# Layer 0 of a two-layer network: an own order of work for each engine

## The diff under test

The work of layer 0 is no longer one list. Each entry is put at a slot of the recurrence; every engine sorts the entries by slot, plus one slot for the kinds of work named in LATE for that engine, and within a slot by RANK. The three ternary stages write banks 3, 6 and 7 in place of bank 3 alone. The MLP steps stand at slots 12 to 28, in place of 6 to 28. The split of the weights w1, w3 and w2 into a high and a low part is done by ScalarE (high) and GpSimd (low), in place of GpSimd alone, and stands at other places. The group norm has four stages in place of three. Cut to its core (of the old order, only one line; the rest is in the functions above):

```diff
-                return (2 if v == "x1" else 6) + k
-            return 4 + k if v == "x1" else 3
+                return (2 if v == "x1" else 4) + k
+            return 4 + k
...
+        TERN_BANKS = (3, 6, 7)
         pj = lambda c, *js: [("proj", c, j) for j in js]
         low_at = lambda c, *js: [("low", c, j) for j in js]
         tr = lambda c, v, *ks: [("tr", c, v, k) for k in ks]
...
+        PROLOGUE = [("norm", 0, 0), ("norm", 0, 1)] + tr(0, "x1", 0, 1) + [("norm", 1, "stat")] + pj(0, 0) + [("cast",)] + pj(0, 1, 2, 7)
+        PROLOGUE += [("z", 0), ("norm", 1, "guess")] + pj(0, 3) + [("e1", 0), ("norm", 1, "newton")] + low_at(0, 3) + pj(0, 4)
+        PROLOGUE += [("sp", 0)] + low_at(0, 4) + [("norm", 1, 1)] + pj(0, 5, 6) + [("ternA", PIECES[0])]
+        PROLOGUE += [("ternA", PIECES[1]), ("tern", PIECES[0], 0)]
+
+        timed = []
+
+        def put(slot, *items):
+            timed.extend((slot, it) for it in items)
+
+        for i in range(N_GLA):
+            put(i, ("rep", i), ("upd", i), ("scan", i), ("read", i))
+        RED_SLOT = [6, 10, 14, 18, 22, 26, 30, 33]
+        for g in range(N_GLA // 4):
+            put(RED_SLOT[g], ("red", g))
+        for n, p in enumerate(PIECES):
+            if n:
+                put(n - 1, ("tern", p, 0))
+            put(n, ("tern", p, 1))
+            put(n + 1, ("tern", p, 2))
+            if n >= 2:
+                put(n - 2, ("ternA", p))
+
+        put(0, *low_at(0, 5, 6), *tr(1, "x1", 0))
+        put(1, *tr(1, "x1", 1))
+        put(2, *pj(1, 0))
+        put(3, *pj(1, 1))
+        put(4, *pj(1, 7, 2))
+        put(6, ("z", 1))
+        put(7, ("e1", 1))
+        put(8, ("sp", 1))
+        put(5, *pj(1, 3))
+        put(6, *pj(1, 4), *low_at(1, 3))
+        put(7, *pj(1, 5), *low_at(1, 4))
+        put(8, *pj(1, 6), *low_at(1, 5))
+        put(9, *low_at(1, 6), *tr(0, "xt", 0))
+        put(10, *tr(0, "xt", 1), *tr(1, "xt", 0))
+        put(11, *tr(1, "xt", 1))
+        SILU_SLOT = [8, 9, 10, 11]
         for c in range(NC):
             for pr in range(2):
...
+                put(SILU_SLOT[2 * c + pr], ("silug", c, pr))
+        FF_SLOT = [12, 13, 14, 15, 16, 17, 18, 19, 21, 22, 23, 24, 25, 26, 27, 28]
+        OUT_SLOT = [14, 15, 16, 17, 18, 19, 20, 21, 23, 24, 25, 26, 27, 28, 29, 30]
+        for s in FF:
+            put(FF_SLOT[s], ("in", s), ("hm", s))
+            put(OUT_SLOT[s], ("out", s))
+        put(22, ("ss", 0))
+        put(34, ("ss", 1))
+        W_SLOT = [29, 30, 30, 31, 31, 32]
+        for j in range(6):
+            put(W_SLOT[j], ("w", ("w1", "w3")[j // 3], j % 3))
+        W2_SLOT = [34, 34, 34]
+        for j in range(3):
+            put(W2_SLOT[j], ("w", "w2", j))
+        put(11, ("ot", 0, 0))
+        put(19, ("ot", 0, 1))
+        put(19, ("otok", 0, 0))
+        put(20, ("otok", 0, 1))
+        GN_SLOT = [22, 23, 24, 25]
+        for n in range(4):
+            put(GN_SLOT[n], ("gn", 0, n))
+        put(27, ("ot", 1, 0))
+        put(26, ("got", 0, 0))
+        put(27, ("got", 0, 1))
+        put(28, ("wo", 0, 0))
+        put(29, ("wo", 0, 1))
+        put(32, ("rms", 0, 0))
+        put(33, ("xat", 0, 0), ("xat", 0, 1))
+        put(33, ("ot", 1, 1))
+
+        SW_AT = 35
+        TAIL = [[("otok", 1, 0)], [("otok", 1, 1)], [("gn", 1, 0)], [("gn", 1, 1)], [("gn", 1, 2)], [("gn", 1, 3)], [("got", 1, 0)], [("got", 1, 1)],
                 [("wo", 1, 0)], [("wo", 1, 1)], [("rms", 1, 0)], [("xat", 1, 0)], [("xat", 1, 1)],
                 [("ln", 0, 1)], [("l1", 0, "x1", 0), ("l1", 0, "x1", 1)]]
-        TAIL_AT = [0, 0, 0, 2, 4, 4, 4, 4, 4, 4, 5, 5, 9, 10]
+        TAIL_AT = [0, 0, 0, 1, 2, 2, 3, 3, 4, 4, 4, 5, 5, 9, 10]
+        for x, at_ in zip(TAIL, TAIL_AT):
+            put(SW_AT + at_, *x)
+        SW_OUT = [2, 3, 4, 5, 6, 7, 8, 9, 10, 11, 12, 13]
         for i, s in enumerate(SWS):
...
+            put(SW_AT + i, ("in", s), ("hm", s), ("qkvw", i))
+            put(SW_AT + SW_OUT[i], ("out", s))
+        SWO_AT = [8, 8, 12]
+        put(SW_AT + SWO_AT[0], ("swout", 0))
+        put(SW_AT + SWO_AT[1], ("ln", 0, 0))
+        put(SW_AT + SWO_AT[2], ("l1", 0, "xt", 0), ("l1", 0, "xt", 1))
+
+        LATE = {"PE": {}, "ACT": {"hm": 1}, "POOL": {"hm": 1, "read": 1},
+                "DVE": {"upd": 1, "scan": 1, "tern": 1, "hm": 1, "tr": 1, "proj": 1, "otok": 1, "wo": 1, "ss": 1, "got": 1, "xat": 1}}
+        RANK = {"PE": ("rep", "in", "tern", "red", "out"), "ACT": ("in", "hm", "ternA"),
+                "POOL": ("read", "tern", "hm"), "DVE": ("tern0", "hm", "upd", "tern", "scan")}
+
+        def order_of(engine):
+
+            def place(entry):
+                slot, it = entry
+                late = LATE[engine].get(it[0], 0) if slot < SW_AT or it[0] == "hm" else 0
+                op = it[0]
+                if engine == "DVE" and op == "tern" and it[2] == 0:
+                    op = "tern0"
+                rank = RANK[engine].index(op) if op in RANK[engine] else len(RANK[engine])
+                return slot + late, rank
+            return PROLOGUE + [it for _, it in sorted(timed, key=place)] + ORDER
+
+        ORDER = []
...
-                claim(3, (t_scl, t_sgn, t_put)[stage], p)
+                b = TERN_BANKS[stage]
+                claim(b, (t_scl, t_sgn, t_put)[stage], p)
                 if stage == 0:
                     pe.wait_ge(*t_abs.upto((p, 0)))
                     pe.wait_ge(*setup.upto("grp"))
-                    last = nc.tensor.matmul(banks[3][:], same_group, ab, start=True, stop=True)
+                    last = nc.tensor.matmul(banks[b][:], same_group, ab, start=True, stop=True)
...
+            for it in order_of("PE"):
...
+                elif op == "w" and it[1] in ("w1", "w3", "w2"):
+
+                    if it[1] == "w2":
+                        act.wait_ge(*red.upto(N_GLA // 4 - 1))
+                    else:
+                        act.wait_ge(*mm.upto(("up", FF[-1])))
+                        act.wait_ge(*y.upto(FF[-3]))
+                    j = [j for j in range(len(JOBS)) if JOBS[j][0] == it[1]][it[2]]
+                    act.wait_ge(s_stg[j % NSTG], 16 * (j // NSTG + 1))
+                    _, col, m, _src = JOBS[j]
+                    nc.scalar.copy(flat(Wh[it[1]])[:, col:col + m], stg[:, j % NSTG, 0:m]).then_inc(*w_high.tick(j))
...
                     link(nc.vector.tensor_scalar(vr, sm, 1.0 / HD, EPS, ALU.mult, ALU.add))
+                elif stage == 2:
                     rsqrt(rs_, vr, 64, 4)
...
+            def low_job(j):
+
+                name, c, m, _src = JOBS[j]
+                pool.wait_ge(*w_high.upto(j))
+                h_, l_ = flat(Wh[name])[:, c:c + m], flat(Wl[name])[:, c:c + m]
+                nc.gpsimd.tensor_tensor(l_, stg[:, j % NSTG, 0:m], h_.bitcast(F32), ALU.subtract).then_inc(*w_split.tick(j))
...
-                    if it[1] == "w2":
-                        pool.wait_ge(*red.upto(N_GLA // 4 - 1))
-                    elif it[1] in ("w1", "w3"):
-                        pool.wait_ge(*y.upto(FF[-1]))
-                    elif it[1] in ("wo0", "wo1", "wr"):
+                    if it[1] in ("w1", "w3", "w2"):
+                        low_job([j for j in range(len(JOBS)) if JOBS[j][0] == it[1]][it[2]])
+                        continue
```

More of the change, by code:

```diff
@@ L316, in build @@
         mm = tally("products_done")
+        w_high = tally("weights_high")
         w_split = tally("weights_split")
@@ L468, in build @@
+        put(4, *pj(1, 7, 2))
[10 more added lines that the diff above has]
+        SILU_SLOT = [8, 9, 10, 11]
         for c in range(NC):
             for pr in range(2):
-                later.setdefault(6 + 2 * c + pr, []).append(("silug", c, pr))
@@ L471, in build @@
[L471 to L504, removed]
@@ L505, in build @@
-        W2 = [("w", "w2", k) for k in range(3)]
-        ORDER += W2[:1]
-        TAIL = [[("otok", 1, 0)], [("otok", 1, 1)], [("gn", 1, 0)], [("gn", 1, 1)], [("gn", 1, 2)], [("got", 1, 0)], [("got", 1, 1)],
+                put(SILU_SLOT[2 * c + pr], ("silug", c, pr))
[4 more added lines that the diff above has]
+            put(OUT_SLOT[s], ("out", s))
@@ L526, in build @@
-        ORDER += [("hm", SWS[-1])] + [("l1", 0, "xt", 0), ("l1", 0, "xt", 1)] + [("out", s) for s in SWS[-LAG:]]
+            put(SW_AT + i, ("in", s), ("hm", s), ("qkvw", i))
[6 more added lines that the diff above has]
+                "DVE": {"upd": 1, "scan": 1, "tern": 1, "hm": 1, "tr": 1, "proj": 1, "otok": 1, "wo": 1, "ss": 1, "got": 1, "xat": 1}}
@@ L603, in build, with spare @@
         ORDER += [("sum", h) for h in range(NT // 2)]
-        def spare(c, i):
-            return 3 if c == 0 else i
+        def spare(c, i, op="otok"):
+            return i if c == 1 else 4 + i if op == "xat" else 3
         def side(last, i):
@@ L866, in ternary @@
                     pe.wait_ge(*setup.upto("grp"))
-                    last = nc.tensor.matmul(banks[3][:], same_group, ab, start=True, stop=True)
```

(56 more changed lines are left out.)

## The program it belongs to

```python
# layer 0, x is [2, 512, 256]; xn = layernorm(x)
def gated_linear_attention(xn):            # 16 heads, key width 8, value width 16
    y = rmsnorm(xn, ln1_w)
    q, k, v, g = y @ Wq, (y @ Wk) * scaling, y @ Wv, y @ Wg + bg
    gk = log_sigmoid(y @ Wkg1 @ Wkg2 + bkg2) / 16
    S = S * exp(gk_t)[..., None] + k_t[..., None] * v_t[..., None, :]   # over 512 steps
    o_t = einsum('bhk,bhkd->bhd', q_t, S)
    o = silu(g) * group_norm(o)
    x = xn + o @ Wo
    h = rmsnorm(x, ln2_w)
    return x + (silu(h @ W1) * (h @ W3)) @ W2

def ternary_mlp(xn):                       # weights to -1, 0, 1 times a scale, in groups of 64
    gate, up = split(xn @ ternary_quant(w_gate_up).T)
    return rms_norm(silu(gate) * up) @ ternary_quant(w_proj).T

x = x + gated_linear_attention(xn) + ternary_mlp(xn)
```

## Baseline

| | before |
|---|---|
| device time, median of 3 runs | 746.05 us (745.1 to 746.08) |
| the profiled execution | 745.92 us, span 744.1 us |
| TensorE matmul busy | 588.2 us, 79% |
| VectorE busy | 491.4 us, 66% |
| ScalarE busy | 298.6 us, 40% |
| GpSimd busy | 220.5 us, 30% |
| scans of the recurrence (L1659) | 32, of 1219 ns, the first at 37.6 us, the last at 230.7 us |

### Its profile

The page is one execution under the profiler, slowest core; times in us unless marked ns, Lnnn a source line. Parts: engine busy times, 40 slices in busy tenths (PEclk is TensorE's granted clock), DMA queues, the critical chain, the costliest instruction groups (busy, mean ns, idle before and its releaser), DMA issues.

```text
span 744.1 us, 10948 instructions
## 1 busy us (share of the span) xinstructions
PE 588.2 (79%) x3674; PEld 415.5 (56%) x3678; DVE 491.4 (66%) x1078; ACT 298.6 (40%) x545; POOL 220.5 (30%) x234
## 2 busy tenths in 40 slices
PE   2665676976844869999878998898887789999990
PEld 2543344755622658889434555455444358888880
DVE  5766566677475855685875877777783247777763
ACT  1634231311201212345334664554542646666640
POOL 2822354524346533447520001001024101211210
PEclk9886998988885989999678999999997899999995
DMA  6201020000012200178995434220006468000005
GB/s 188 63 29 42 15 68 1 0 1 0 1 28 58 80 1 1 39 147 170 265 216 101 82 59 80 44 53 2 2 24 235 170 229 324 30 22 30 29 23 183
DMA packets 32733, 58.36 MB, mean 78 GB/s; under 512 B 6822, under 2 KB 24646, under 8 KB 30118
## 3 DMA queue, kind: packets, MB, share of 16 engines
q1 hardware_dynamic: 30422, 52.32, 26.8%
q0 software_dynamic: 1872, 5.13, 1.9%
q10 hardware_dynamic: 384, 0.20, 0.1%
HBM read 41.84 MB, written 15.51 MB: 77 GB/s over the span
## 4 chain that ended last, share of the span: by engine, by line
PE 35%; DVE 9%; DMA 4%; ACT 3%; POOL 2%; issue 2%; SPq 1%; another core or an unknown queue 0%; ACTq 0%; POOLq 0%; DVEq 0%
PE bank L797 18%; PE bank L1060 4%; PE bank L791 4%; PE bank L1037 3%; DVE small L1788 3%; PE bank L1010 3%; DMA Qs<-mT 1%; PE bank L1039 1%; DMA pieces<-P 1%; PE bank L1012 1%; ACT PTa L1340 1%; SPq L692 1%; PE bank L1077 1%; DMA yt<-results 1%; POOL P3c L2216 1%
## 5 line engine op out<-in xcount | busy, mean ns | idle before, releaser
L1788 DVE TENSOR_REDUCE small<-bank 128x1 f32<-128x256 f32 (+3 forms) x256 | 107.6, 482 | 15.6 <-PE bank L1012 14.6
L1010 PE MATMUL bank<-Ks,Qs 96*128 96x256 bf16 (+3 forms) x256 | 66.5, 327 | 8.3 <-DVE small L1788 5.2
L2064 DVE TENSOR_TENSOR wl<-wall,wh 128x1024 fp32r<-128x1024 f32 x46 | 56.2, 1222 | 22.1 <-ACT wh L1458 20.0
L1037 PE MATMUL bank<-Qs,Ks 99*128 99x512 bf16 (+3 forms) x256 | 62.2, 319 | 10.5 <-DMA Qs<-mT 6.3
L1340 ACT ACTIVATE PTb<-bank 128x512 f32<-128x512 f32 (+1 forms) x96 | 44.2, 530 | 39.2 <-PE bank L1039 30.7
L1340 ACT ACTIVATE PTa<-bank 128x512 f32<-128x512 f32 (+1 forms) x96 | 43.8, 532 | 39.3 <-PE bank L1039 30.5
L1037 PEld LDWEIGHTS bank<-Qs,Ks 99*128 99x128 bf16 x256 | 26.2, 102 | 55.5 <-issue 27.8
L1012 PE MATMUL bank<-maskb,identb 128*128 128x128 bf16 x256 | 55.2, 234 | 0.0
L1039 PE MATMUL bank<-identb,maskb 128*128 128x128 bf16 x256 | 49.4, 229 | 1.0 <-issue 1.0
L1458 ACT CAST wh<-wall 128x1024 fp32r x46 | 48.0, 1044 | 2.0 <-issue 0.9
L797 PE MATMUL bank<-wall,hT 128*128 x184 | 43.5, 379 | 0.8 <-ACT hT L1473 0.8
(11 more groups left out here) (363 smaller groups left out, 1580.8 us busy)
## 6 DMA issues: line engine op xcount, KB each, us to landing
wall<-e_pack SPq DMA_DIRECT2D x8, 1536.0 KB, 7.9
Qs<-pieces SPq DMA_DIRECT2D x48, 128.0 KB, 6.0
stg<-w_pack SPq DMA_DIRECT2D x18, 256.0 KB, 2.7
pieces<-P SPq DMA_DIRECT2D x9, 512.0 KB, 10.2
wf<-t_pack SPq DMA_DIRECT2D x12, 256.0 KB, 2.7
Ks<-pieces SPq DMA_DIRECT2D x8, 384.0 KB, 5.3
sorted_rows<-blank SPq DMA_DIRECT2D x1, 2944.0 KB, 14.2
Ks<-pieces SPq DMA_DIRECT2D x8, 256.0 KB, 5.5
```

What stands on the lines that cost most here:

```text
L1010: nc.tensor.matmul(banks[b][:, o:o + w], Q[0:96, h, i * P:(i + 1) * P], K[0:96, h, 0:w], start=True, stop=False)
L1037: nc.tensor.matmul(banks[b][:, o:o + w], K[0:99, h, j * P:(j + 1) * P], Q[0:99, h, j * P:CH], start=True, stop=False)
L1788: last = nc.vector.tensor_reduce(mxv[:, i, h:h + 1], banks[b][:, o:o + w], AX.X, ALU.max, negate=True)
L2064: nc.vector.tensor_tensor(weight_part("l", i, half), wall[:, bass.ds(place + half * KC * EI, KC * EI)], weight_part("h", i, half).bitcast( ...
```

## A guess before measuring

Hand-over between engines following one list was taken to bound layer 0's recurrence. Slots of 63, 82 and 15 us made 160 against 196; 36 - 14 + 4 = 26 us gain, so 720 us, range 702 to 742.

## Measured

The edit saved 6.0% of the run time.

| | before | after |
|---|---|---|
| device time, median of 10 runs | 744.61 us (740.96 to 750.7) | 700.11 us (697.98 to 703.23) |
| ratio, 95% interval | | 0.9404 [0.9376, 0.9432] |
| span of the profiled execution | 744.1 us | 699.1 us |
| TensorE matmul busy, same 3674 products | 588.2 us | 571.4 us |
| VectorE busy | 491.4 us | 495.1 us |

The kernel became 6% faster, 44.5 us. Where the 45.0 us between the two spans lie is read from five moments in the VectorE timelines: the first scan's start, the thirteenth's start, the last one's end, the start of the copy of the second chunk's readout (otok), and the end of the last residual sum of layer 0. "Slots 0 to 12" means from the first scan's start to the thirteenth's, "the MLP slots" from there to the last scan's end.

What follows compares the result with a forecast made beforehand.

Steps and rivals of the forecast that it cites:

- the sum for the recurrence: Layer 0's 32 slots: 63, 82 and 15 us make 160, against 196 before; 14 us of that gain given back.
- That hand-over bounds the recurrence, not an engine: Layer 0's recurrence, 196 us: VectorE and TensorE each 67% busy; engines following one list wait for each other's products.
- Price per slot: the fuller of two engines: Recurrence: slots 0 to 11 cost VectorE's operations, near 63 us; slots 12 to 30 cost TensorE's products, 82 us.
- Five lighter slots at 3 us, 15 us: Recurrence: five lighter slots at 3 us each add 15 us to the priced slots.
- 14 us given back for uneven slots and a clock of 0.83: Recurrence: 14 us off the gain, for group norm and residual work on VectorE in slots 19 to 33 and TensorE's clock.
- 4 us gained behind the recurrence: The 28 us after the recurrence: splitting the weights on two engines and earlier takes off about 4 us.
- The way to a slower end: MLP from slot 12: 16 steps at 6 us a slot, early part not shortened, about 755 us; chance of slower 0.13.

## Afterwards

### Why the prediction was right in its direction and wrong in its size

The step that failed is the sum for the recurrence. It priced each slot by its fuller engine, 160 us with 15 for five lighter slots, and gave 14 back for uneven slots and a low clock: 174 us. The recurrence took 141.6: in place of the 14 us it lost 2 against the priced slots, and in place of the five lighter slots it held one scan of 1.2 us.

The main cause of the measured gain is that waits for hand-overs between the engines went out of the slots of the recurrence. It has two parts. With the three banks of the ternary stages put back to one, the new order took 720.91 us against 699.29 with three: the banks are worth 21.6 us, all of them in slots 0 to 12, from the first scan's start to the thirteenth's (81.3 us with one bank, 55.1 with three). That kernel with one bank is still 24.0 us below the kernel before, 744.86 us in the same runs: this is the rest of the change together, and it lies in the stretch from the thirteenth scan to the end of the last (the MLP slots), 106.0 us before and 85.0 with one bank. There TensorE waited 33.3 us for VectorE in the kernel before and 8.9 in the changed one. The new order needs its lateness (VectorE, ScalarE and GpSimd take a product a slot after TensorE made it): without it the kernel took 732.26 us, and without lateness and banks 751.84. But the old list had part of that lateness already, and with neither lateness nor banks the MLP slots still took only 89.7 us. So which piece of the rest brings the 24.0 us stays open.

- **That hand-over bounds the recurrence, not an engine.** Right. VectorE and TensorE were each busy two thirds of it. Afterwards VectorE is busy 94% of slots 0 to 12 and TensorE 87% of the MLP slots. The Trainium skill's page "Perfetto Trace Analysis", section "Optimization Strategy", says that the same gap repeating on the engine that should be full can mean that there is too little SBUF or PSUM for the next tile. The trace agrees: with one bank for the three ternary stages VectorE idled 11 times before the digits (the second stage) and 11 times before the scale (the first), 16.7 us in all; with three banks, 0.2 us.
- **Price per slot: the fuller of two engines.** Right, within 12% and 3%. Slots 0 to 11 were put at 63 us by VectorE's operations; the twelve steps from the first scan to the thirteenth took 56.1. Slots 12 to 30 were put at 82 us by TensorE's; the nineteen steps from the thirteenth scan to the last took 84.3.
- **Five lighter slots at 3 us, 15 us.** Wrong. Behind those two stretches the recurrence holds only the last scan itself, 1.2 us: 32 slots are 31 steps and one scan, and the slots beyond belong to the stretch after it. What stood there shows as the longer end (below), 8.1 us.
- **14 us given back for uneven slots and a clock of 0.83.** Wrong, with the 15 above the largest mis-sized term. The recurrence took 56.1 + 84.3 + 1.2 = 141.6 us, below the bare 160; its MLP slots lost 2 us against the bare 82, not 14. The clock did not stay at 0.83 either: it was 0.87 in slots 0 to 12 and 0.96 in the MLP slots. It had been carried over from a trace in which TensorE waited. Some of the uneven work was moved behind the last scan and not spared; but up to the copy of the second chunk's readout, where that work is counted too, the gain from the first scan on is still 44.6 us (205.4 to 160.7), against 22 forecast for the recurrence and 4 behind it.
- **4 us gained behind the recurrence.** Wrong in sign. The stretch from the last scan's end to the copy of the second chunk's readout (otok) grew by 8.1 us, from otok to the end of layer 0 by 1.5. The first chunk's second norm and the MLP's last scaling, which ran between scans before, run after the last one now. The stretch to otok is 19.2 to 19.5 us with and without banks and lateness, so neither of these made it longer. That the norm and the scaling did is read from the traces; no kernel was run with them put back.
- **The way to a slower end** was 6 us a slot for the MLP from slot 12 on, about 755 us. It did not happen: one such slot took 3.82 us, and the mean of the nineteen steps was 4.4. The kernel with lateness and banks both undone took 751.84 us, close to the 755, but not by this way: its MLP slots took 4.7 us each, and its time was lost in slots 0 to 12 (96.5 us) and in the SwiGLU. That the numbers meet is chance.

In sum: 26 us were forecast. The recurrence gave some 33 us more (7 in slots 0 to 12, 14 for the light slots, 14 not given back, less 2 in the MLP slots), the stretch behind it 14 less (9.6 lost where 4 were to be gained), which with small differences makes the 45 between the two spans.

### What to carry to other kernels

Where engines hand work over in a fixed order and two of them are busy two thirds each, look for hand-overs that close a loop within one step. Give each stage that crosses engines its own bank (21.6 us here), and let each engine take a product a step after it is made (without that, the new order lost 33.0). Price such a schedule by the fuller engine of each step; here a further share taken off for uneven steps was wrong. But look at what the new places move behind the last step: there it cost 8.1 us before the next stage could start.

When a part of a change is undone to price it, check how much of that part the old kernel had. Here undoing the lateness went further back than the old kernel, and the total alone, 7.0 us slower, hid that one stretch had gained 16.2 us.

### What the hardware showed that was not expected

TensorE's granted clock was lower the more of the waits were put back. For slots 0 to 12, with about the same products, the granted clock and matmul busy time in the windows were, in the new order with three ternary banks and the lateness, 0.87 and 41.58 us (174 products), without the lateness 0.78 and 46.19 (173), with one bank 0.71 and 54.35 (177), and without either 0.64 and 58.27 (173). These are means over stretches at both of its levels, 1.2 and 2.4 GHz: in the one-bank kernel the granted clock was 0.50 from 60 to 62.5 us and 1.00 from 68 to 70, and a ternary product shows 0.63 us in the first stretch and 0.38 in the second, as in the kernel after. The same hand-over stands in both. First:

```profile
60.24 0.63 PE L898 MATMUL bank<-scl,grp 128*128 128x512 bf16 x1
...
60.91 0.69 DVE L1646 SCALAR_TENSOR_TENSOR tern<-bank,sgn 128x512 bf16<-128x512 f32 x1 [1.13 <-PE bank L898]
```

Then:

```profile
68.42 0.38 PE L898 MATMUL bank<-scl,grp 128*128 128x512 bf16 x1
68.84 0.69 DVE L1646 SCALAR_TENSOR_TENSOR tern<-bank,sgn 128x512 bf16<-128x512 f32 x1 [0.70 <-PE bank L898]
```

VectorE waited 1.13 us behind the product of 0.63 us and 0.70 behind that of 0.38. So at the lower level the same wait was 0.43 us longer. How the 21.6 us of the bank divide between the waits as such and the slower clock was not measured.
